# Dense counts streamed past stationary features, four groups at a time, and eight row slots in the aggregation of a graph network

**Trace summary.** The page is one execution under the profiler, slowest core; times in us unless marked ns, Lnnn a source line. Parts: engine busy times, 40 slices in busy tenths (PEclk is TensorE's granted clock), DMA queues, the critical chain, the costliest instruction groups (busy, mean ns, idle before and its releaser), DMA issues. The chain is left out here.

```text
span 7987.2 us, 168547 instructions
## 1 busy us (share of the span) xinstructions
PE 6670.2 (84%) x53406; PEld 5416.4 (68%) x53407; DVE 4413.3 (55%) x5989; ACT 2287.4 (29%) x3783; POOL 5624.9 (70%) x5903
## 2 busy tenths in 40 slices
PE   5999999788887888986888888888768888888886
PEld 4777776687887787875666666666656666666564
DVE  7888885322223232225656666666566656666665
ACT  5888885000000000002222222222322222222223
POOL 5666663677776777766777777777477777777774
PEclk9999999898988888887989988989888989898897
DMA  6666665677777777763222222222222222222222
GB/s 208 242 254 245 249 248 173 244 273 276 284 269 261 276 272 277 286 218 115 69 72 68 68 73 68 68 73 68 80 67 73 68 65 76 65 75 66 68 70 74
DMA packets 409731, 1226.49 MB, mean 154 GB/s; under 512 B 119676, under 2 KB 212948, under 8 KB 360991
## 3 DMA queue, kind: packets, MB, share of 16 engines
q1 hardware_dynamic: 207943, 741.50, 25.9%
q0 software_dynamic: 188528, 235.73, 13.5%
q10 hardware_dynamic: 13160, 248.08, 7.8%
HBM read 943.27 MB, written 281.57 MB: 153 GB/s over the span
## 5 line engine op out<-in xcount | busy, mean ns | idle before, releaser
L2118 POOL DMA_INDIRECT data<-q_rows,idx x3328 | 3168.1, 952 | 1117.1 <-issue 996.9
L984 POOL DMA_INDIRECT data<-h_parts,idx x2508 | 2411.4, 961 | 1063.1 <-issue 910.2
L1120 PE MATMUL p_z<-hs,adj 128*128 128x192 bf16 x22442 | 2118.5, 252 | 71.3 <-issue 65.5
L1120 PEld LDWEIGHTS p_z<-hs,adj 128*128 128x128 bf16 x22442 | 1946.5, 100 | 329.3 <-issue 134.9
L2257 ACT COPY back<-p_back 128x1024 f32<-128x1024 f32 x418 | 423.2, 1012 | 2376.1 <-PE p_back L2144 2376.1
L2328 DVE TENSOR_TENSOR_SCAN run<-reset,run,p_turn 128x1024 f32<-128x1024 bf16 x416 | 974.0, 2341 | 139.3 <-PE p_turn L2191 135.9
L1277 ACT CAST adj<-p_count 128x1012 bf16<-128x1012 f32 x836 | 920.2, 1101 | 148.5 <-PE p_count L1106 125.8
L580 DVE TENSOR_TENSOR hot<-p_ramp,ends 128x2048 f32<-128x2048 f32 x416 | 949.6, 2283 | 0.2
L2150 PE MATMUL part<-hot,t 128*128 128x128 f32 x6688 | 902.2, 293 | 45.2 <-issue 45.2
L2150 PEld LDWEIGHTS part<-hot,t 128*128 128x128 f32 x6688 | 872.5, 211 | 45.8 <-issue 45.8
L2144 PEld LDWEIGHTS p_back<-ident,run 128*128 128x128 f32 x3344 | 429.5, 158 | 577.5 <-issue 577.5
(11 more groups left out here) (363 smaller groups left out, 6139.4 us busy)
## 6 DMA issues: line engine op xcount, KB each, us to landing
adj<-counted SPq DMA_DIRECT2D x304, 1568.0 KB
counted<-adj ACTq DMA_DIRECT2D x76, 3136.0 KB
reset<-flags SPq DMA_DIRECT2D x208, 512.0 KB
data<-q_rows,idx POOLq DMA_INDIRECT x3328
data<-h_parts,idx POOLq DMA_INDIRECT x2508
feat<-in_ea_blocks SPq DMA_DIRECT2D x208, 128.0 KB
ea<-in_ea_cols SPq DMA_DIRECT2D x154, 88.0 KB
rden<-node_rows SPq DMA_DIRECT2D x50, 256.0 KB
```

The costliest lines, as they stand in the source:

```text
L984: pool.indirect_dma_start(out=data[:, p % HELD, j, 0:PARTS], out_offset=None, in_=table[:, :], in_offset=bass.IndirectOffsetOnAxis(ap=idx[ ...
L1120: mm = pe.matmul(p_z[:, 0:PARTS], adj[:, (q + LAG) % 2, hi, :], hs[:, hi, :], start=(hi == 0), stop=(hi == BLOCKS - 1))
L2118: pool.indirect_dma_start(out=data[:, r, j, :], out_offset=None, in_=q_rows[:, :], in_offset=bass.IndirectOffsetOnAxis(ap=idx[:, r, j:j + ...
```

**Timings so far.**

| what | value |
|---|---|
| median of 3 runs | 7992.35 us (7990.18 to 7993.54) |
| time of the profiled execution | 7988.91 us |
| its span | 7987.2 us |
| granted TensorE clock, mean | 0.901 |
| PE busy | 6670.2 us (84%) |
| PEld busy | 5416.4 us (68%) |
| DVE busy | 4413.3 us (55%) |
| ACT busy | 2287.4 us (29%) |
| POOL busy | 5624.9 us (70%) |

**Computes.**

```python
def conv(h, W, b):
    m = jnp.concatenate([h[dst], h[src], edge_attr], axis=1) @ W + b
    return jax.ops.segment_sum(m, dst, num_segments=n_nodes)
h = jax.nn.relu(conv(x, W1, b1))
h = jax.nn.relu(conv(h, W2, b2))
return conv(h, W3, b3)
...
def _pna_layer(x, src, dst, edge_attr, ...):
    e = edge_attr @ We.T + be
    m = jnp.concatenate([x[dst], x[src], e], axis=-1) @ Wp.T + bp
    # sum, mean, min, max and std of m over each node's edges
    agg = jnp.concatenate([mean, mn, mx, std, ssum], axis=-1)
    out = jnp.concatenate([agg, agg * amp, agg * att], axis=-1)
    out = jnp.concatenate([x, out], axis=-1) @ Wo.T + bo
    out = out @ Wl.T + bl
    # batch norm over the nodes, relu
...
x = _layernorm(x + _L0_gnn_ref(...), axis=-1)
x = _layernorm(x + _L1_gnn_ref(...), axis=-1)
```

**Change tried.** In convolutions two and three the four dense groups of a turn are multiplied together. Their counts come in 14 chunks of seven blocks, each with all four groups, through a ring of seven chunks, in the SBUF space of the two old buffers. Features are now stationary (128 columns of two parts, then 64 of the third) and the 484 counts of four groups move past, so that the sums of all four groups come out transposed in two PSUM banks at the end of the turn. VectorE adds the three parts, TensorE turns the result back and places it, and the four groups are added to the accumulator at the last gathered group of the turn. The dense work is spread over the turn in quarters. In the aggregation the gathered rows and their indices have eight slots and a turn has eight groups; feat, t3 and reset keep four. The nodes finished in the last two turns are taken after the last group. The scratch for DMA descriptors is 8192 bytes a partition.

```diff
 GE = G * P
-SLOTS = 4
+SLOTS = 8
+HELD_T = 4
...
+    QUARTER = lambda q: range(q * BLOCKS // NQ, (q + 1) * BLOCKS // NQ)
+    PACES = (8, 15, 19)
+    HC, RING, WS = 7, 7, GC * WIN
+    CHUNKS = BLOCKS // HC
+    assert CHUNKS * HC == BLOCKS and CHUNKS == 2 * RING
+    ring = adj[:, :, :, :].rearrange("p b h n -> p (b h n)").rearrange("p (r g h n) -> p r g h n", r=RING, g=NQ, h=HC)
...
+            z_t = sb("z_t", [D, NQ * WS])
+            z_rows = sb("z_rows", [P, NQ, D])
+            to_window = sb("to_window", [P, NQ, P])
...
+        p_high, p_low = p_count[:, 0, 0, 0:NQ * WS], p_count[0:D, 0, 1, 0:NQ * WS]
+        p_rows = p_count[:, 1, 0, 0:NQ * D].rearrange("p (q f) -> p q f", q=NQ)
+        p_places = p_count[0:D, 1, 1, :].rearrange("p (q n) -> p q n", q=NQ)
...
-            def bring(to, of, half):
-
-                sp.dma_start(adj[:, to, half * HALF:(half + 1) * HALF, :].rearrange("p h n -> p (h n)"),
-                             counted[of].rearrange("a p n -> (a p) n")[:, half * HALF * P:(half + 1) * HALF * P])\
-                  .then_inc(s_load[to][half], 16)
-
-            def bring_next(k, q):
-
-                for half in (0, 1):
-                    if half:
-                        sp.wait_ge(s_z, k * NQ + (q + 2))
-                    else:
-                        sp.wait_ge(s_mid, k * NQ + (q + 1))
-                    gate(sp)
-                    if not isinstance(k, int) or q + 2 < NQ:
-                        bring(q % 2, bass.ds(k * NQ + (q + 2), 1), half)
-                    elif q + 2 == NQ and not last:
-                        bring(0, slice(0, 1), half)
+            def bring(k, c):
+
+                of = counted[bass.ds(k * NQ, NQ)].rearrange("g p n -> p g n")
+                sp.dma_start(ring[:, c % RING].rearrange("p g h n -> p g (h n)"), of[:, :, c * HC * P:(c + 1) * HC * P])\
+                  .then_inc(s_chunk[c % RING], 16)
+
+            def bring_next(k, c):
+
+                sp.wait_ge(s_used, k * CHUNKS + (c + 1))
+                gate(sp)
+                if c < RING:
+                    bring(k, c + RING)
+                elif not isinstance(k, int):
+                    bring(k + 1, c - RING)
...
-                        if not first and hi % HALF == 0:
-                            pe.wait_ge(s_load[q % 2][hi // HALF], k * (8 * NQ) + 16 * (q // 2 + 1))
-                            gate(pe)
-                        if layer > 1 and hi % HS_PIECE == 0:
-                            pe.wait_ge(s_hs[hi // HS_PIECE], 16)
                         mm = pe.matmul(p_z[:, 0:PARTS], adj[:, (q + LAG) % 2, hi, :], hs[:, hi, :],
                                        start=(hi == 0), stop=(hi == BLOCKS - 1))
-                        if not first and hi == HALF - 1:
-                            mm.then_inc(s_mid, 1)
-                        if not first and hi in PACES:
-                            mm.then_inc(s_pace, 1)
                     if i in between:
                         between[i]()
                 mm.then_inc(s_z, 1)
+
+            def dense_quarter(k, q):
+                if q == 0:
+                    pe.wait_ge(s_zs, k + 1)
+                    gate(pe)
+                for hi in QUARTER(q):
+                    c, h = hi // HC, hi % HC
+                    if h == 0:
+                        pe.wait_ge(s_chunk[c % RING], k * 32 + 16 * (c // RING + 1))
+                        gate(pe)
+                    if layer > 1 and hi % HS_PIECE == 0:
+                        pe.wait_ge(s_hs[hi // HS_PIECE], 16)
+                    counts = ring[:, c % RING, :, h, 0:WS]
+                    start, stop = hi == 0, hi == BLOCKS - 1
+                    pe.matmul(p_high, hs[:, hi, 0:2 * D], counts, start=start, stop=stop)
+                    mm = pe.matmul(p_low, hs[:, hi, 2 * D:], counts, start=start, stop=stop)
+                    if h == HC - 1:
+                        mm.then_inc(s_used, 1)
+                    elif hi - QUARTER(q)[0] in PACES:
+                        mm.then_inc(s_pace, 1)
+
+            def settle(k):
+
+                pe.wait_ge(s_zs, k + 2)
+                pe.wait_ge(s_z_rows, k + 1)
+                gate(pe)
+                for q in range(NQ):
+                    t = pe.transpose(p_rows[0:WS, q, :], z_t[:, q * WS:(q + 1) * WS], chip.ident[0:D, 0:D])
+                t.then_inc(s_z_back, 1)
+                pe.wait_ge(s_z_rows, k + 2)
+                pe.wait_ge(s_to_window, k * NQ + NQ)
+                pe.wait_ge(s_dense_added, k * NQ + 1)
+                gate(pe)
+                for q in range(NQ):
+                    pe.matmul(p_places[:, q, :], z_rows[0:WS, q, :], to_window[0:WS, q, :], start=True, stop=True)\
+                      .then_inc(s_dense, 1)
...
-                        if not first:
-                            for q in done_with(pos):
-                                scatter(k, q, k * H + (nth[pos] + 1 + BEFORE))
-
                         if pos == POS_P[-1] and not first:
+                            settle(k)
                             turn(k, pos)
+                    elif first:
+                        between = {}
+                        between[1] = lambda pos=pos: turn(k, pos - 1)
+                        between[2] = lambda pos=pos: by_window(k, pos, None)
+                        between[5] = lambda pos=pos: turn(k, pos)
+                        dense(k, POS_E.index(pos), between=between)
                     else:
-                        between = {}
-                        if pos - 1 in POS_P or first:
-                            between[1] = lambda pos=pos: turn(k, pos - 1)
-                        if first:
-                            between[2] = lambda pos=pos: by_window(k, pos, None)
-                            between[5] = lambda pos=pos: turn(k, pos)
-                        dense(k, POS_E.index(pos), between=between)
+                        dense_quarter(k, POS_E.index(pos))
+                        if pos - 1 in POS_P:
+                            turn(k, pos - 1)
...
+            def sum_pieces(k):
+
+                v.wait_ge(s_used, k * CHUNKS + CHUNKS)
+                v.wait_ge(s_z_back, k + 1)
+                v.tensor_copy(z_t[:, :], p_high[D:2 * D, :]).then_inc(s_z_half, 1)
+                v.wait_ge(s_z_half, 2 * k + 1)
+                v.tensor_tensor(z_t[:, :], z_t[:, :], p_high[0:D, :], ALU.add).then_inc(s_z_half, 1)
+                v.wait_ge(s_z_half, 2 * k + 2)
+                v.tensor_tensor(z_t[:, :], z_t[:, :], p_low, ALU.add).then_inc(s_zs, 1)
+
+            def copy_rows(k):
+
+                v.wait_ge(s_z_back, k + 2)
+                v.tensor_copy(z_rows[0:WS, :, :], p_rows[0:WS, :, :]).then_inc(s_z_rows, 1)
...
-                        dense_begin = {q: dense_begin_of(k, q) for q in done_with(pos)}
                         if pos == POS_P[-1]:
-                            begin = begin_of(k, pos)
                             finished = quads_of(v, chip.quads, k - 1)
-                        for q in done_with(pos):
-                            sum_z(k, q)
-                        if pos == POS_P[-1]:
+                            sum_pieces(k)
                             nodes(finished)
                         sum_places(k, pos)
-                        for q in done_with(pos):
-                            finish_dense(k, q, k * H + (nth[pos] + 1 + BEFORE), dense_begin[q])
                         if pos == POS_P[-1]:
-                            finish(k, pos, begin)
+                            copy_rows(k)
+                            for q in range(NQ):
+                                finish_dense(k, q, k * H + (nth[pos] + 1 + BEFORE), dense_begin_of(k, q))
+                            finish(k, pos)
...
-        feat = sb("feat", [G * FE, SLOTS, P])
-        t3 = sb("t3", [P, SLOTS, G, 3, D])
-        reset = sb("reset", [P, SLOTS, GE], BF16)
+        feat = sb("feat", [G * FE, HELD_T, P])
+        t3 = sb("t3", [P, HELD_T, G, 3, D])
+        reset = sb("reset", [P, HELD_T, GE], BF16)
...
+        def nodes_left(eng, body, ready=None):
+
+            low, _ = quads_of(eng, chip.nodes, last_k - 1)
+            _, high = quads_of(eng, chip.nodes, TURNS - 1)
+            finished_quads(eng, (low, high), body, ready)
...
                 for two in range(SLOTS // 2):
                     load(k, two, False)
-                nodes(sp, k, load_nodes)
+                    if 2 * two + 2 == HELD_T:
+                        nodes(sp, k, load_nodes)
...
             def turn_of_four(k, r, has_next):
                 body(k, r, has_next)
-                if r == 0:
+                if r == 0 and not isinstance(k, int):
                     nodes(pe, k, of_nodes, lambda: scanned(k))
 
             pe.wait_ge(s_ready, 1)
             turns(pe, turn_of_four)
             sum_stage(NG, SLOTS - 1)
             pe.wait_ge(s_ones, 2)
-            nodes(pe, TURNS, of_nodes)
+            nodes_left(pe, of_nodes)
             of_nodes(QUADS - 1, END * P)
...
```

(85 more changed lines are left out.)

**After the run.** The kernel now needs 12.5% more time.

The changed kernel took 8989.39 us (8982.9 to 8993.94, eight runs) beside 7992.95 us (7980.77 to 7995.45) for the kernel before: the ratio is 1.125, with a 95% interval of 1.1238 to 1.1262. It is 12.5% slower.

The account below looks back on a forecast made before the run. The prediction took GpSimd's gathers to bound the convolutions and the aggregation. It added 54 us for the aggregation's ends and 10 us for both convolutions to 7992 us, rounded to 8050 us, with a range of 7995 to 8120 us.

Parts of the forecast that it names:

- the price of the dense product: Convolutions two and three: at 0.44 ns a column, 196 matmuls of 484 columns turn 33.2 us a turn into 41.8 us.
- GpSimd sets the pace, with TensorE at or just under 55 us a turn and 10 us for both convolutions: Convolutions two and three: 44 gathers take 55 us a turn; TensorE stays within that, now and then overrunning, costing 10 us together.
- the aggregation's end costs 27 us a pass, 54 us for two: Behind the last group: two whole quads left, about 22 us each, less about 16 us for an earlier last add.
- half the descriptor scratch is free: DMA descriptor scratch: halving it was taken to cost nothing.
- the deeper slots shorten nothing: Aggregation: gathers set the pace, 159 in 200 us, and their number stays, so the stretch cannot shorten by much.
- a busier engine should hold the clock higher: TensorE in the convolutions: granted clock, 0.85 before, should rise and regain part of the 8.6 us added a turn.

**Why the prediction named the direction and missed the size.**

The kernel got slower, as forecast, and would have by the aggregation's part of the change alone (69 us). But some 60 us were forecast and 997 came, nearly all from a cost that the prediction did not name.

**The main cause.** The kernel went from 7993 to 8989 us because its dense product goes from 128 to 64 stationary columns and back at every block, and each change of width costs TensorE 0.112 us at full clock. There are 196 changes in a turn and 38 turns in the two convolutions: 22 us a turn, about 835 us in all. With both matmuls 128 columns wide, the same columns streamed and only VectorE's adding adapted, the kernel took 8144 us: 845 of the 997 us were gone, and the spacing of the matmuls fell from 318 to 205.7 ns. With the widths in runs of at most seven, 32 changes a turn, it took 8307 us and each change still showed as 0.11 us. In the traces, with equal widths a weight load starts one matmul ahead of its own and is hidden; at a change of width it starts only with its own, and it takes 96 or 106 ns. The Trainium skill, in "TensorEngine Tiling (Array Packing)", section "Key Properties", says that changing the tiling mode drains the engine, and in "Tiling Modes" it lists 128 by 64 beside 128 by 128 as a mode of its own. The traces agree that a change between these widths costs time, 0.112 us each; that this time is a drain they do not show.

**The step that failed: the price of the dense product.** The prediction took 0.44 ns for each moving column and made 33.2 us a turn into 41.8 us. The price came from a run of matmuls that all had 128 stationary columns. It holds for such a run: 205.7 ns for 484 columns are 0.425 ns each, and 196 of them 40.3 us. But the new stream had two widths, and its dense part took 196 times 318 ns, 62 us a turn. The product's columns were counted and the shapes of its weights were not. On columns and full clock alone, the Trainium skill's "TensorE: Matmul & The Clock Gate", section "Back-to-back issue gap", has a formula for the gap of a single matmul without its weight load, 484 / 2.4 + 2.5, by which an estimate is 204 ns; the 205.7 ns of equal widths agree, and the 318 ns of the mixed stream do not. For a stream with weight loads the same section states about 131 ns at 512 columns; the trace does not agree, with 205.7 ns at 484 columns, and the measurement decides.

**The step that GpSimd sets the pace, with TensorE at or just under 55 us a turn and 10 us for both convolutions.** The limit was read rightly for before, 55 us for 44 gathers, but the change moved it. With 62 us of dense work TensorE's turns took 78.9 us in the mean of convolution two and 79.9 us in three, and so the gathers took 1451 and 1470 us where they had taken 1044 and 1046. Even with equal widths the small price did not come true. The prediction's own terms, 48.5 us busy and 8.6 us more, are 57.1 us a turn, 2.1 us above GpSimd's 55, and over 38 turns that would have been 80 us; it set a higher clock and four scatters fewer against them and put the rest at 10. With both matmuls 128 wide a turn of TensorE measured 56.5 us in the mean of convolution two, and that kernel lay 79 us above the one that changes the aggregation alone (8065 us). With the second matmul of a block, and so the features' third part, left out for 96 of 98 blocks it fell to 8067 us. So these 79 us are TensorE's as well. A large part appears as longer pauses: 65 us instead of 39 us between the convolutions' gathers, because TensorE finishes what it still has when the gathers are done.

**The step that the aggregation's end costs 27 us a pass, 54 us for two.** The mechanism was right and the term too small: the aggregation's part of the change alone, with the old convolutions, cost 69 us. In the changed kernel the pauses behind the two aggregations grew by 34 and 37 us. There the two left-over quads cost 45 us in the first aggregation, close to the 44 that were said: from the last group's add to the short quad's statistics it was 57.1 us instead of 12.5. The add was put 12 us or so after the last gather, 16 us sooner than before; it came 22 us after it, only 9 us sooner than the 31 us of before. In the kernel with the aggregation's part alone a quad took 24.4 us from statistics to statistics in place of 21.0 us. Taking one of the two quads under the gathers again gave 49 us back for both passes.

**The steps put at nothing: half the descriptor scratch is free, and the deeper slots shorten nothing.** Both stand within these runs. With the half scratch and the old convolutions, convolution three's gathers took 1047.6 us beside 1046.1 us, and the first aggregation's took 2089 us with four slots and with eight.

**The step that a busier engine should hold the clock higher.** The granted clock in the stretch from 2200 to 2400 us went from 0.85 to 0.91. What this gave back is not measured by itself; it did not keep TensorE under 55 us.

**What to carry to other kernels.**

Before swapping operands to save weight loads, list the shape of every stationary operand in the new order, not only the columns streamed: a price per column from a run of equal shapes says nothing about a stream that alternates. Where one operand is narrower, fill it up to the others' width or issue it in long runs; here the filling was free, as seven matmuls of 484 moving columns took 1.55 us with 64 stationary columns and with 128. And add up the new turn of every engine: where it passes the pace setter's by even 1.5 us a turn, as 56.5 us did 55 here, expect its backlog at the end of each stage, and keep per-stage work such as finished nodes under the slower engine instead of behind it.

**What the runs showed that was not expected.**

- A change between 128 and 64 stationary columns costs 0.112 us at full clock, measured with 196 changes a turn (318 against 205.7 ns a matmul) and with 32 (1.55 us for seven matmuls, of which 1.44 us are the matmuls). The weight load at a change starts with its own matmul, where it otherwise starts one matmul ahead.
- At the lower of the clock's two levels, 1.2 GHz, from 2070 to 2073.5 us of the changed kernel (granted clock 0.50), the mixed stream takes 0.535 us a matmul; from 2001.5 to 2003 us of the kernel with equal widths (0.50 too) one with equal widths takes 0.40 us. A change of width costs about 0.13 us there.
- With equal widths, 484 columns behind a fresh weight load of 128 columns take 205.7 ns, 0.425 ns a column; the 506-column matmuls of convolution one in the kernel before take 0.42 ns a column (two of them 0.59 us, one 0.38 us). So reading the counts as four runs of 121, 1792 bytes apart, costs nothing that shows.
- With 20 us less work a turn for TensorE the granted clock fell to 0.77, where it was 0.91 with that work:

```profile
2100.00:2300.00 200.00, 145.50 (x713) 85.98 (x714) 56.91 (x119) 9.81 (x28) 151.24 (x161) 0.77 0.85 279
```
